# Head ends and the final norm of a graph attention kernel: the order of the last tile's work, the residual's fetch and the norm's operations

**Profile.** One profiled execution on the slowest core, in us unless ns is written; L12 is line 12 of the kernel. 1 busy time (PEld: TensorE's weight loads), 2 busy tenths in 40 slices (PEclk: granted clock), 3 DMA queues, 4 the chain that ended last, 5 costly groups with the idle time before them and its releaser, 6 DMA issues.

```text
span 1133.8 us, 16515 instructions
## 1 busy us (share of the span) xinstructions
PE 1079.6 (95%) x5563; PEld 876.5 (77%) x5563; DVE 526.3 (46%) x968; ACT 329.0 (29%) x541; POOL 54.8 (5%) x123
## 2 busy tenths in 40 slices
PE   6799999989999999999999998999999899999993
PEld 4587777777878888778888887878888788888882
DVE  5687776532134444413344441234444403455568
ACT  4334354411322222322222222322222232222242
POOL 1200101000000000000000000000000000000018
PEclk9899999999999999999999999999999999999997
DMA  8395453211102111101111110111111000011132
GB/s 309 104 277 196 152 188 105 78 47 38 38 27 80 41 29 43 45 0 57 62 45 45 45 33 12 37 60 45 45 45 45 23 0 23 23 45 45 45 113 90
DMA packets 31304, 78.78 MB, mean 69 GB/s; under 512 B 3205, under 2 KB 13695, under 8 KB 27942
## 3 DMA queue, kind: packets, MB, share of 16 engines
q1 hardware_dynamic: 30262, 71.02, 19.3%
q0 software_dynamic: 1008, 7.34, 1.8%
HBM read 60.97 MB, written 17.38 MB: 69 GB/s over the span
## 4 chain that ended last, share of the span: by engine, by line
PE 72%; DVE 4%; issue 2%; ACT 1%; DVEq 0%; PEldq 0%
PE wps L69 15%; PE wps L70 15%; PE wps L71 15%; PE sps L69 8%; PE sps L70 8%; PE sps L71 8%; PE tps L842 4%; DVE h L1194 1%; DVE h L1105 1%; DVE sps L1064 1%; DVE logs_in L1058 0%; ACT m_hi L1028 0%; PE sps L888 0%; PE tps L873 0%; DVE pt_lo L1086 0%
## 5 line engine op out<-in xcount | busy, mean ns | idle before, releaser
L69 PE MATMUL sps<-hT_hi,qt_hi 128*128 128x512 f32 (+1 forms) x480 | 179.7, 374 | 0.0
L69 PE MATMUL wps<-g_hi,pt_hi 128*128 128x512 f32 (+1 forms) x400 | 159.3, 398 | 11.7 <-DVE pt_lo L1086 11.7
L70 PE MATMUL sps<-hT_lo,qt_hi 128*128 128x512 f32 (+1 forms) x480 | 170.2, 355 | 0.0
L71 PE MATMUL sps<-hT_hi,qt_lo 128*128 128x512 f32 (+1 forms) x480 | 169.9, 354 | 0.0
L70 PE MATMUL wps<-g_lo,pt_hi 128*128 128x512 f32 (+1 forms) x400 | 157.9, 395 | 0.0
L71 PE MATMUL wps<-g_hi,pt_lo 128*128 128x512 f32 (+1 forms) x400 | 157.7, 394 | 0.0
L1086 DVE TENSOR_TENSOR pt_lo<-tps,pt_hi 128x512 fp32r<-128x512 f32 (+1 forms) x120 | 66.2, 557 | 152.3 <-ACT pt_hi L969 78.2
L967 ACT CAST pt_hi<-tps 128x512 fp32r<-128x512 f32 (+1 forms) x120 | 56.7, 479 | 262.7 <-PE tps L842 262.7
L71 PEld LDWEIGHTS sps<-hT_hi,qt_lo 128*128 128x128 f32 x480 | 91.2, 190 | 14.6
L70 PEld LDWEIGHTS sps<-hT_lo,qt_hi 128*128 128x128 f32 x480 | 91.4, 190 | 11.1
L69 PEld LDWEIGHTS sps<-hT_hi,qt_hi 128*128 128x128 f32 x480 | 90.8, 189 | 10.7
(11 more groups left out here) (221 smaller groups left out, 1631.0 us busy)
## 6 DMA issues: line engine op xcount, KB each, us to landing
logs_in<-log_counts SPq DMA_DIRECT2D x40, 625.0 KB, 3.9
log_counts<-log_round SPq DMA_DIRECT2D x40, 157.0 KB, 3.0
raw<-in_Wv SPq DMA_DIRECT2D x4, 1024.0 KB, 5.0
raw<-in_Ws SPq DMA_DIRECT2D x4, 1024.0 KB, 6.3
M_all<-m_out SPq DMA_DIRECT2D x16, 256.0 KB, 3.1
A_all<-o_a SPq DMA_DIRECT2D x16, 256.0 KB, 2.7
a_raw<-A_all POOLq DMA_DIRECT2D x4, 1024.0 KB, 5.1
raw<-in_Wl SPq DMA_DIRECT2D x3, 1024.0 KB, 8.2
```

The lines of the kernel that those rows point to most:

```text
L69: nc.tensor.matmul(out, l_hi, r_hi, start=start, stop=False, skip_group_check=True)
L70: nc.tensor.matmul(out, l_hi, r_lo, start=False, stop=False, skip_group_check=True)
L71: return nc.tensor.matmul(out, l_lo, r_hi, start=False, stop=stop, skip_group_check=True)
```

**Old kernel.**

| what | us |
|---|---|
| time before, median of 3 runs (1134.14 to 1136.69) | 1134.37 |
| the profiled execution's own time | 1135.47 |
| its span | 1133.8 |
| TensorE matmuls busy | 1079.6 (95%) |
| VectorE busy | 526.3 (46%) |
| ScalarE busy | 329.0 (29%) |
| GpSimd busy | 54.8 (5%) |
| TensorE idle for pt_lo of L1086, from 400 us on, 4 times | 11.7 |
| TensorE idle for the addition of L1105, 3 times | 2.5 |
| start of the last matmul of the kernel | 1118.12 |
| VectorE's shift of the last tile (L1071), from 1101.38 | 1.05 |
| the same operation of the third head's last tile, from 889.93 | 0.17 |
| last VectorE operation of the norm (L1201), 0.69 long, starts at | 1130.38 |
| x's rows and beta added on GpSimd (L820), ten operations from 1101.13 | 15.75 |

**Computes.**

```python
h = jnp.maximum(_layernorm(x, axis=-1), 0.0)
q = (h @ Wq + bq).reshape(n, H, OUT_DIM)
k = (h @ Wk + bk).reshape(n, H, OUT_DIM)
v = (h @ Wv + bv).reshape(n, H, OUT_DIM)
alpha = jnp.einsum('ehc,ehc->eh', q[dst], k[src]) / np.sqrt(OUT_DIM)
attn = ...            # softmax of alpha over the edges that end in one node
agg = jax.ops.segment_sum(attn[:, :, None] * v[src], dst, num_segments=n).reshape(n, HC)
x_attn = agg + h @ Wskip + bskip
x_lin = x_attn @ Wlin + blin
t = x_lin + x_attn[:, :OUT_DIM]
mu, var = ...         # mean and variance of each row of t
out = x + gamma * (t - mu) / jnp.sqrt(var + 1e-05) + beta
```

**Modification.** At the end of each head the last tile gets the second bank (`wps[1]`). TensorE does two groups of the ninth tile's application, the first two groups of the last tile's transposes, the ninth tile's third group, the last group of transposes, and then the last tile's application. ScalarE and VectorE take their parts in the same order, with the split of the next head's M behind the last tile's probabilities. In the last head x is fetched by GpSimd's queue, into memory of its own, once the last g is made, and beta is added then. The value row's bias is added ahead of the tile's attention. The norm is two VectorE operations per tile (subtract the mean and multiply by gamma; multiply by the reciprocal deviation and add x plus beta) in place of one on ScalarE and two on VectorE or GpSimd, in four batches of tiles in place of three. Every store of the output waits for one counter.

```diff
 
         sps = ctx.enter_context(nc.psum_tensor("sps", [P, 3 * 512], F32))
...
-        EARLY = NT - 3
-        BATCHES = [(0, EARLY), (EARLY, NT - 1), (NT - 1, NT)]
+        BATCHES = [(0, 4), (4, 7), (7, NT - 1), (NT - 1, NT)]
 
         def use(h, i):
...
@@ -813,15 +805,17 @@
                 pool.wait_ge(a_used, h + 1)
                 pool.dma_start(keep["a_raw"][:, :, :], dram["A"][h]).then_inc(a_in, 16)
 
+
+            pool.wait_ge(a_used, H + 1)
+            for start, end in ((0, NT // 2), (NT // 2, NT - 1)):
+                pool.dma_start(x[:, start:end, :], io["x"][start * P:end * P, :].rearrange("(t p) d -> p t d", p=P)
+                               ).then_inc(x_in, 16)
+            pool.dma_start(x[0:LAST, NT - 1, :], io["x"][(NT - 1) * P:N, :]).then_inc(x_in, 16)
             pool.wait_ge(x_in, 48)
             pool.wait_ge(row_in, 32)
             for t in range(NT):
                 p = rows_of(t)
                 nc.gpsimd.tensor_tensor(x[0:p, t, :], x[0:p, t, :], beta[0:p, :], ALU.add).then_inc(xb_done, 1)
-            for t in range(EARLY):
-                pool.wait_ge(xb_done, t + 1)
-                pool.wait_ge(zg_done, t + 1)
-                nc.gpsimd.tensor_tensor(y[:, t, :], y[:, t, :], x[:, t, :], ALU.add).then_inc(out_early, 1)
 
         @block.tensor
         def _(pe):
...
+            def last_tiles(h, n):
+
+                pe.wait_ge(w_free[0], use_pv(h, NT - 2) + 1)
+                apply_group(0, 0, n)
+                apply_group(1, 0, n)
+                pe.wait_ge(exp_done, n + 2)
+                transposes(0, n + 1)
+                transposes(1, n + 1)
+                apply_group(2, 0, n)
+                transposes(2, n + 1)
+                pe.wait_ge(w_free[1], use_last(h) + 1)
+                for g in range(len(TG)):
+                    apply_group(g, 1, n + 1)
 
             def rows_times(s, i, before):
...
                         transposes(g, n)
                         if g == 0:
                             pe.wait_ge(qt_lo, n + 2)
                         scores(g, n + 1)
+
+                with pe.Fori(0, NT - 2) as t:
+                    n = NT * h + t
+                    turn_and_score(n)
                     apply(h, t, n)
-                n = NT * h + NT - 1
-                pe.wait_ge(exp_done, n + 1)
-                for g in range(len(TG)):
-                    transposes(g, n)
-                apply(h, NT - 1, n)
+                n = NT * h + NT - 2
+                turn_and_score(n)
+                last_tiles(h, n)
 
         @block.scalar
...
             start_head(H - 1)
-            with act.Fori(0, EARLY) as t:
+            with act.Fori(0, 4) as t:
                 step(H - 1, t)
-            step(H - 1, EARLY)
+            step(H - 1, 4)
             batch_std(0)
-            z(0, EARLY // 2)
+            step(H - 1, 5)
+            step(H - 1, 6)
+            step(H - 1, 7)
+            batch_std(1)
             n = NT * H - 2
             take_pt(n)
             softmax(n + 1)
-            z(EARLY // 2, EARLY)
             take_pt(n + 1)
-            for b in (1, 2):
-                batch_std(b)
-                z(*BATCHES[b])
+            batch_std(2)
+            batch_std(3)
 
...
+            def add_last(h, n):
+                dve.wait_ge(share_done, n + 2)
+                dve.wait_ge(w_done[1], use_last(h) + 1)
+                nc.vector.scalar_tensor_tensor(out=y[:, NT - 1, :], in0=wps[1][:, :], scalar=share[:, :],
+                                               in1=y[:, NT - 1, :], op0=ALU.mult, op1=ALU.add).then_inc(w_free[1], 1)
 
...
+            def center(t):
+                p = rows_of(t)
+                nc.vector.scalar_tensor_tensor(out=y[0:p, t, :], in0=y[0:p, t, :], scalar=mv[0:p, t, 0:1],
+                                               in1=gamma[0:p, :], op0=ALU.subtract, op1=ALU.mult).then_inc(zg_done, 1)
+
+            def batch_scale(b):
                 start, end = BATCHES[b]
                 dve.wait_ge(std_done, b + 1)
-                step(nc.vector.reciprocal(rstd[:, start:end], std[:, start:end]))
-                nc.vector.scalar_tensor_tensor(out=nmr[:, start:end], in0=mv[:, start:end, 0], scalar=-1.0,
-                                               in1=rstd[:, start:end], op0=ALU.mult, op1=ALU.mult).then_inc(norm_ready, 1)
-
-            def times_gamma(t):
+                nc.vector.reciprocal(rstd[:, start:end], std[:, start:end]).then_inc(scale_done, 1)
+
+            def put_out(t):
                 p = rows_of(t)
-                dve.wait_ge(z_done, t + 1)
-                nc.vector.tensor_tensor(y[0:p, t, :], y[0:p, t, :], gamma[0:p, :], ALU.mult).then_inc(zg_done, 1)
-
-            def finish(t):
-                times_gamma(t)
+                dve.wait_ge(scale_done, [start <= t < end for start, end in BATCHES].index(True) + 1)
                 dve.wait_ge(zg_done, t + 1)
                 dve.wait_ge(xb_done, t + 1)
-                p = rows_of(t)
-                nc.vector.tensor_tensor(y[0:p, t, :], y[0:p, t, :], x[0:p, t, :], ALU.add).then_inc(out_late, 1)
+                nc.vector.scalar_tensor_tensor(out=y[0:p, t, :], in0=y[0:p, t, :], scalar=rstd[0:p, t:t + 1],
+                                               in1=x[0:p, t, :], op0=ALU.mult, op1=ALU.add).then_inc(out_ready, 1)
+
+            def finish(t):
+                center(t)
+                put_out(t)
 
...
                 row_max(n + 1)
+                split_pt(n + 1, (0, 1))
+                add_head(h, NT - 2, n)
+                take_share(NT - 1, n + 1)
+                split_pt(n + 1, (2,))
                 dve.wait_ge(m_hi_done, h + 1)
                 nc.vector.tensor_tensor(m_r[1][:, :, :], keep["m_raw"][:, :, :], m_r[0][:, :, :].bitcast(F32),
                                         ALU.subtract).then_inc(m_ready, 1)
-                add_head(h, NT - 2, n)
-                take_share(NT - 1, n + 1)
-                split_pt(n + 1)
-                add_head(h, NT - 1, n + 1)
+                add_last(h, n + 1)
 
             h = H - 1
             start_head(h)
-            with dve.Fori(0, EARLY) as t:
+
+            def last_step(t, var=None, scale=None, done=()):
                 n = NT * h + t
                 take_share(t, n)
                 split_pt(n)
+                if var is not None:
+                    batch_var(var)
                 row_max(n + 1)
-                q_lo(t + 2, n + 2)
+                if isinstance(t, int) and t == NT - 2:
+                    add_v(t)
+                else:
+                    q_lo(t + 2, n + 2)
+                    add_v(t)
+                if scale is not None:
+                    batch_scale(scale)
+                for d in done:
+                    finish(d)
+                if isinstance(t, int) and t == NT - 2:
+                    split_pt(n + 1, (0, 1))
                 add_head(h, t, n)
                 tile_stats(t)
+
+            with dve.Fori(0, 4) as t:
+                last_step(t)
             dve.wait_ge(row_in, 32)
-            n = NT * h + EARLY
-            take_share(EARLY, n)
-            split_pt(n)
...
+            last_step(4, var=0)
+            last_step(5, scale=0, done=(0, 1))
+            last_step(6, done=(2, 3))
+            last_step(7, var=1)
+            last_step(8, scale=1, done=(4,))
+            n = NT * h + NT - 1
+            take_share(NT - 1, n)
+            split_pt(n, (2,))
+            add_v(NT - 1)
+            batch_var(2)
+            finish(5)
+            finish(6)
+            batch_scale(2)
+            finish(7)
+            finish(8)
+            add_last(h, n)
             tile_stats(NT - 1)
-            batch_var(2)
-            batch_norm(2)
-            finish(NT - 1)
+            batch_var(3)
+            center(NT - 1)
+            batch_scale(3)
+            put_out(NT - 1)
 
 
```

More of the change, by code:

```diff
@@ L736, in attend @@
         rstd = sb("rstd2", [P, NT], F32)
-        nmr = sb("nmr2", [P, NT], F32)
-        x = q[:, :, :].rearrange("p c n -> p (c n)").rearrange("p (t d) -> p t d", t=NT)
+        x = keep["x_late"]
         h_r = [sb(f"hT_{x}", [P, KT, NP], F32R) for x in ("hi", "lo")]
@@ L760, in attend @@
         st_done, yb_done = sem("st_done"), sem("yb_done")
-        var_done, std_done, norm_ready = sem("var_done"), sem("std_done2"), sem("norm_ready")
-        z_done, zg_done, xb_done, out_early, out_late, out_stored = (
-            sem("z_done"), sem("zg_done"), sem("xb_done"), sem("out_early"), sem("out_late"), sem("out_stored"))
+        var_done, std_done, scale_done = sem("var_done"), sem("std_done2"), sem("scale_done")
+        zg_done, xb_done, out_ready, out_stored = sem("zg_done"), sem("xb_done"), sem("out_ready"), sem("out_stored")
         block = ctx.enter_context(nc.Block())
-        W0, W1, START = 11 + NT, 11, NT // 2
+        W0, W1, START = 10 + NT, 12, NT // 2
         hps = tps[1:]
-        EARLY = NT - 3
-        BATCHES = [(0, EARLY), (EARLY, NT - 1), (NT - 1, NT)]
```

(67 more changed lines are left out.)

**After the run.** New time over old: 0.973, so faster.

The kernel after takes 1104.82 us (median of 4 runs, 1103.92 to 1105.79), beside 1134.26 us for the kernel before on the same chip: a ratio of 0.973, 95% interval 0.9709 to 0.9752. The profiled execution took 1103.92 us, the fastest of the four, with a span of 1102.2 us; the spans differ by 31.6 us.

A forecast was written before the change was run, and what follows sets the result against it. TensorE was taken to bound the kernel, standing still at both places of the change. 1134.4 - 16.2 (three heads' ends) - 9.0 (kernel's end) = 1109.2; with 1 us allowed for extra work, the forecast was 1110.4 us, between 1106 and 1117.

The forecast's parts named there:

- both places: Ends of the first three heads and the kernel's end after the last head: 16.2 and 9.0 us to gain.
- the range: Whole kernel: forecast time between 1106 and 1117 us, with 1110.4 as the point forecast.
- its allowance: Last head: 1 us allowed for VectorE's extra work and for GpSimd's additions beside it.
- 16.2 at the heads' ends: First three heads' ends: ninth tile's work covers the last tile's transposes, M's parts come later; three ends give 16.2 us.
- 9.0 at the end of the kernel: After the last head, where VectorE sets the end: 1124.8 in place of 1133.8, so 9.0 us.
- the third end, 5.4 us: End of the third head: the next head would begin at 901.5 in place of 906.90, 5.4 us earlier.
- the wait of 2.66 us: Third head's end: TensorE waits 2.66 us for the probabilities' split, as ScalarE and VectorE are busy with M's parts.
- an operation of two sources in SBUF at 0.97 us: After the last head: 12 VectorE operations at 0.97 us, within about 16 us of work up to the last addition.
- the shift (1.05 us against 0.17, which gave its 0.9): Last exponential's shift: 1.05 us beside GpSimd's additions, 0.17 without them; the exponential could begin near 1101.6.
- The slower kernel that the forecast feared: Last head: row maxima held back some 3 us in ten tiles, low clock after waits, about 1142 us; slower 0.02.

**Why the prediction was partly wrong.**

The direction and both places were right. The sum of the gains was too small, and the time came out 1.2 us below the range. Two steps failed: VectorE's operations behind the last head were priced by a row that GpSimd had slowed (3.4 us too little gain), and the insides of the heads were put at nothing (3.6 us too little). Laid beside the spans, the forecast had 25.2 us ahead of its allowance (16.2 at the heads' ends, 9.0 at the end of the kernel), and 31.6 came.

**What made the kernel faster.** At the ends of the first three heads TensorE no longer stands waiting for the last tile's split probabilities: 15.0 of the 31.6 us. At the end of the last head it is 12.4 us, and most of that is because GpSimd no longer works beside VectorE: between the last exponential and the last tile's addition VectorE does 12 operations of two 128 x 512 sources in SBUF in either kernel, which are busy for 16.8 us before and 9.0 after. TensorE's order is 1.3 of the 12.4: with it alone put back, the last head took 24.7 us and not 23.4 from the ninth tile's first matmul to the end. The third part, 3.6 us, is faster matmul passes inside the heads, since a small buffer (nmr2) ahead of the transposed input (hT) was dropped.

**The heads' ends: 16.2 forecast, 15.0 measured.** The forecast took the third end, 5.4 us, three times. That end gave 5.55 and the second 5.52, but the first only 3.9, since the kernel before had no low clock there: after the same wait of 2.66 us its matmuls ran at 1.00, and at the other two ends at 0.62 to 0.64 in the windows behind the wait. One end was read and taken for all three. The total came close all the same, because the sum took away every wait, whatever had made it.

The cause was also wider than told. The forecast put the wait of 2.66 us down to ScalarE and VectorE being busy with the split of M, the next head's score matrix. Three things made it. With TensorE's order and the split of M both put back, the wait was 1.67 us and an end 1.9 us longer. With TensorE's order alone put back it was 0.75, so moving the split of M takes off 0.9, and TensorE's order the last 0.75. With the ninth tile's addition and share ahead of the splits as well it was 2.67 again, so they had made 1.0 of it. M had to move first: with its split ahead, either order of TensorE gives waits of 1.64 to 1.67 us.

The 15.0 us then add up. The two orders give 5.8 (1.9 at each end), and the addition behind the splits 3.0. The 1.2 GHz level that is gone from the second and third end gives 3.3 (1.6 each); the run with the addition first had it at two ends too, for 1.5 and 1.6 us. The last tile's own bank gives 2.9, by difference and not in a run of its own: the kernel with all but the bank put back at these ends has 17.7 us at full clock, against 18.7 before, where TensorE still waited 0.84 us for the addition.

**The end of the kernel: 9.0 forecast, 12.4 measured.** This is the step whose price was wrong. The forecast priced an operation of two sources in SBUF at 0.97 us, from a row of the kernel before. That row stood beside GpSimd's additions (L824 runs from 1116.84 for 11.3 us), so its time was one with contention, while the change empties GpSimd there. The same operation took 0.75 us in the eight tiles ahead, with nothing on GpSimd, so the kernel before had the right price in its own trace. At 0.75, 12 operations ahead of the last addition and two after it are 3.1 us less, and 3.4 were missing. The run with GpSimd kept busy beside the norm shows it: most of these operations went from 0.75 to about 1.6 us, and the kernel from 1104.8 to 1110.9 (5.7 us more by the ratios to the kernel before). The stretch from the last row maximum's shift to the last tile's addition grew by 7.5 us, from 13.75 to 21.2; the change had shortened it by 9.1, from 22.8. The forecast knew that GpSimd had stretched the shift (1.05 us against 0.17, which gave its 0.9) and didn't carry that to the rows beside it. The page "SBUF — State Buffer" of the Trainium skill, section "Who interferes with whom", says that a VectorE instruction with two SBUF inputs contends with a GpSimd instruction that reads SBUF. The traces agree for operations of 128 x 512: about 1.6 against 0.75 for two SBUF inputs in eight of ten cases, and no change (0.73) where one input is in PSUM.

**The insides of the heads: nothing forecast, 3.6 measured.** The diff drops the tensor nmr2, and the two parts of hT, the only tensors allocated after it, move down by 64 bytes in each partition. With nmr2 allocated again and nothing else changed, a pass over a tile went from 14.79 back to 14.87 us, as before the change, and a head's inside from 190.1 to 191.0. The address explains 3.2 of the 3.6 us. Why it matters is open.

**The allowance for VectorE's extra work: nothing measured.** The forecast allowed 1 us for it and lay 1.2 above its own sum of 1109.2. GpSimd's additions of beta now run from the first tile of the last head into the second (14.7 us from 962.91) and stretched one VectorE operation there to 1.77 us, but TensorE never waited for it: the list of its waits has no row of VectorE behind 300 us. The slower kernel that the forecast feared, 1142 us by late row maxima, did not come: a pass over a tile in the last head took 14.8 us, as in the heads ahead.

The other 0.6 us is ahead of the first head. The start of the first head's first product lies between 272.7 and 275.4 us in the seven kernels with the change, so 0.6 is within what varies there. And the profiled execution is the fastest of four, so the medians are 29.4 us apart and not 31.6.

**What to carry to other kernels.**

Before pricing new work by a row of the trace, look at what the neighbouring engine does in that row: if the change takes the neighbour away, the row's price goes too. Where an engine waits at a recurring place, read each recurrence, as a wait of the same length may or may not bring the low clock. Order the producer's queue first (what the waiting engine needs, ahead of all else) and the waiting engine's own order after that.

**What the runs showed that was not expected.**

- The place of a matmul's moving operand: 64 bytes per partition changed a pass of 14.79 us to 14.87, in kernels with the same TensorE instructions; why was not tried.
- Waits of 2.66 to 2.68 us ahead of the same matmuls brought the 1.2 GHz level at two of three ends in both kernels that had them, at different ends; waits of 1.64 to 1.67 us and of 0.75 did not, at nine ends. What decides between the ends is open.
- The end of the last head gained from an emptied neighbour and not from fewer operations: 12 operations of two 128 x 512 sources on VectorE in either kernel, 16.8 us before and 9.0 after.
- GpSimd's additions on 128 x 512 slow a VectorE operation of two 128 x 512 sources in SBUF from 0.75 to about 1.6 us, and even one of 128 x 2 (L1182, 0.81 us beside them; the same form at L1204 of the kernel after takes 0.17).
